# Attention over 2048 keys: two more pairs of heads taken one head at a time, and column products cut into four array-column groups

## The chip, the cores and the metric

The kernel runs on the eight cores of one Trainium2 chip, as one launch. Every core computes 512 of the 4096 tokens (four cores per batch element) and needs nothing from the others. The metric is the device time of the slowest core in microseconds (us). Engines: TensorE (PE, with its weight loads listed apart as PEld), VectorE (DVE), ScalarE (ACT), GpSimd (POOL) and SyncE (SP), which issues DMAs.

## The reference

```python
def _L0_attn_ref(x, Wq, Wk, Wv, Wo):          # H = 16 heads, D = 16
    q, k, v = split_heads(x @ Wq), split_heads(x @ Wk), split_heads(x @ Wv)
    qc = q - q.mean(axis=-1, keepdims=True)
    kc = k - k.mean(axis=-1, keepdims=True)
    cov = jnp.einsum('bhsd,bhtd->bhst', qc, kc) / D
    var_comp = jnp.var(q, axis=-1, ddof=1)[..., :, None] * jnp.var(k, axis=-1, ddof=1)[..., None, :] / D
    attn = jax.nn.softmax(cov + var_comp, axis=-1)
    out = jnp.einsum('bhst,bhtd->bhsd', attn, v)
    return out.transpose(0, 2, 1, 3).reshape(b, s, e) @ Wo

x = _layernorm(x + _L0_attn_ref(x, Wq, Wk, Wv, Wo))
x = _layernorm(x + _L0_ffn_ref(x, ...))       # 256 -> 1024 -> 1024 -> 1024 -> 256, silu gate, two gelus
```

x is (2, 2048, 256). The feed-forward part is not touched by the change.

## The kernel before

**The data.** Each centred query and key feature is split into three bf16 parts (high, middle, low), so that bf16 products reach f32 accuracy. A head has 18 rows of such features (16 features, the variance, and an edge row that carries the maximum). Two heads are a pair p (0 to 7), its heads are side 0 and side 1. `Q[p % 3][side]` and `K[p % 3][side]` hold a head's rows in three slots: 54 "heavy" rows and 54 "light" ones. Side 0 has its heavy rows on partitions 0 to 53, side 1 on 64 to 117.

**Row products (L782 to L799, `row_unit`).** For the softmax each query needs its maximum over the keys. A unit makes two blocks of 128 queries x 512 keys from the heavy rows alone and puts them side by side into half of `ps_row`. For a pair in `ALONE` both blocks are of one head (they lie on the same array rows); for the others one block is of side 0 and one of side 1 (different array rows). A pair has 16 units, the layer 128. VectorE reduces each unit (L621, `part_max`), after the last of a head or pair it makes the negative maximum in two bf16 parts (L628 to L632), and SP writes these into an edge row of Q (L348, `store_max`). `MAXIMA` lists which heads' maxima are made after which unit, and for which quad they are needed.

**Column products (L801 to L815, `column`).** 128 keys x 512 queries from all rows (108 or 118 of them), with the maximum already in the sum, into one of three banks `ps_col`. ScalarE takes the exponential into `probs` (L513). Four columns are a quad g (0 to 63, eight per pair); e is 0 to 3 within it. For a pair in `ALONE` a quad is of one head; for the others two columns of each side.

**Sums (L817 to L827, `sum_keys`).** For each of a quad's four columns one f32 product with V (17 columns: the head's 16 and the ones of the denominator), each on its own group of 32 array columns, accumulating in `ps_sum`. The four stand in four partition groups. An f32 product is two matmul records, so a quad has eight. When a head (`ALONE`) or a pair ends, ScalarE copies `ps_sum` to `acc[n]` (L488); `SUMS` lists these.

**Turns (L829 to L844, `turn`).** Four small f32 products per `acc[n]` add the groups and turn them to queries x features, into `ps_row`. They can only start when all units are done. `TURN_SLOT` spreads them over positions (g, e) from `TAIL`, the quad in which units end; `T_SLOT` places the transposes of the first heads.

**The order on TensorE.** 14 units are issued during the projections. Then, per column e of quad g: the column, the units due (`UNITS_BEFORE`, at least half a unit per column and more where a maximum is needed `LEAD` units ahead), at e = 2 the sums of quad g - 1, then turns. In the first six columns three warm-up products follow each (L741).

```python
for _k in range(4 * QUADS):
    _ahead += max([1 / 2] + [(min(unit + 1 + LEAD, UNITS) - _ahead) / (4 * quad - _k) for _, _, unit, quad in MAXIMA if 4 * quad > _k])
    UNITS_BEFORE.append(min(UNITS, int(_ahead + 1e-6)))
```

In before this gives 14 units ahead of quad 0, 38 ahead of quad 8, then two per quad, and 128 at quad 53.

**Loads.** A pair's rows come back from DRAM in twelve DMAs (L303 to L313, `load_rows`): per tensor and side two for the heavy rows and one for the light. Pair p + 3 can be loaded once the exponentials of pair p are done; SP issues these DMAs and those of `store_max` in one hand-written order (L376 to L383). Meanwhile GpSimd moves the feed-forward weights in 22 chunks. ScalarE looks at 12 of these chunks in 24 steps between exponentials (L523, one each seven columns from column 48, `LOOK_AT`).

## Time and profile before

| | us |
|---|---|
| median of 3 runs | 357.07 (355.23 to 358.09) |
| the profiled execution | 358.06 |
| its span, core 7 | 356.1 |
| its other cores | 343.1 to 351.6 |
| TensorE busy on core 7 | 332.0 |
| VectorE busy | 227.2 |
| ScalarE busy | 224.7 |

The span of a core goes from its first to its last instruction. The profiled execution's time is 2.0 us more than the span of its slowest core. TensorE's busy time is the union of overlapping records. A matmul's recorded duration contains its way through the array, so the step from one start to the next tells what it costs in a row of others, and the duration does not.

### The profile page before, as it was taken

The page shows a single profiled execution, that of the slowest core. Times are in us where ns is not written, and L with a number is a line of the kernel's source. Part 1 is how long each engine was busy: PE and PEld are TensorE (multiplying, and loading weights), DVE is VectorE, ACT ScalarE, POOL GpSimd, SP SyncE. Part 2 cuts the span into 40 slices and gives each one's busy share as a digit, 9 for nine tenths or more (in the row PEclk, how much of TensorE's full clock was granted, in tenths as well). Part 3 has the DMA queues.
Part 4 walks back from the last instruction along what each step waited for, and adds up shares of the span by engine and source line. Part 5 has one row for each costly group of instructions (what it writes and reads, how often), then busy time and mean ns, then how long its engine had stood idle before and what let it go on. Part 6 is the DMA issues. An engine that isn't in the chain of part 4 may idle for free.

```text
span 356.1 us, 4594 instructions; the slowest of 8 cores (343.1 to 356.1 us)
## 1 busy us (share of the span) xinstructions
PE 332.0 (93%) x1697; PEld 154.1 (43%) x1697; DVE 227.2 (64%) x302; ACT 224.7 (63%) x438; POOL 45.6 (13%) x80
## 2 busy tenths in 40 slices
PE   5997799999799989999999999989979999999994
PEld 3343365322122222222222222443457888888884
DVE  3875269999788888888888888961155721211225
ACT  1686013567578888889889888758665643324343
POOL 9438000101111211111111121100000000000000
PEclk9899679999999999999999999989999999999999
DMA  7666840187766666857668646610000000000001
GB/s 190 210 205 122 239 124 7 20 202 193 209 188 187 181 181 183 256 161 191 181 168 231 179 131 157 197 60 1 2 4 2 0 0 2 0 0 2 0 1 59
DMA packets 22398, 41.17 MB, mean 116 GB/s; under 512 B 7654, under 2 KB 13582, under 8 KB 22374
## 3 DMA queue, kind: packets, MB, share of 16 engines
q0 software_dynamic: 7200, 23.98, 23.9%
q1 hardware_dynamic: 15174, 16.87, 17.0%
q8 instruction: 15, 0.25, 0.3%
q14 instruction: 9, 0.07, 0.1%
HBM read 24.32 MB, written 4.95 MB: 82 GB/s over the span
## 4 chain that ended last, share of the span: by engine, by line
PE 66%; DMA 12%; DVE 10%; SPq 6%; ACT 4%; issue 1%; ACTq 0%
PE ps_row L931 20%; PE ps_col L814 13%; PE ps_sum L825 12%; PE ps_row L797 9%; DVE part_max L621 7%; PE ps_col L777 4%; DMA Q<-q_rows 4%; DMA Q<-max_part 3%; PE ps_col L751 2%; SPq L312 2%; DMA x_in<-in_x_keys 2%; PE ps_col L931 2%; PE ps_row L841 1%; SPq L313 1%; SPq L311 1%
## 5 line engine op out<-in xcount | busy, mean ns | idle before, releaser
L621 DVE TENSOR_REDUCE part_max<-ps_row 128x2 f32<-128x1024 f32 x128 | 150.2, 1219 | 32.8 <-PE ps_row L797 32.8
L513 ACT ACTIVATE probs<-ps_col 128x512 f32<-128x512 f32 x256 | 138.9, 599 | 36.2 <-PE ps_col L814 31.4
L814 PE MATMUL ps_col<-Q,K 108*128 108x512 bf16 (+1 forms) x256 | 89.7, 388 | 4.0 <-DMA Q<-max_part 3.6
L825 PE MATMUL ps_sum<-probs,V 128*17 128x512 f32 x512 | 68.2, 605 | 0.7 <-ACT probs L513 0.7
L797 PE MATMUL ps_row<-K,Q 54*128 54x512 bf16 x256 | 55.9, 407 | 8.1 <-DMA K<-k_rows 4.8
L931 PE MATMUL ps_row<-hid,weights 128*128 128x512 f32 x256 | 59.9, 397 | 0.0
L814 PEld LDWEIGHTS ps_col<-Q,K 108*128 108x128 bf16 (+1 forms) x256 | 22.5, 105 | 76.2 <-ACT probs L513 48.9
L931 PEld LDWEIGHTS ps_row<-hid,weights 128*128 128x128 f32 x256 | 48.4, 189 | 11.3
L710 DVE TENSOR_TENSOR hid<-raw,hid 128x512 fp32r<-128x512 f32 x24 | 16.5, 688 | 48.6 <-ACT hid L572 48.5
L797 PEld LDWEIGHTS ps_row<-K,Q 54*128 54x128 bf16 x256 | 15.5, 111 | 50.6 <-issue 29.2
L571 ACT ACTIVATE raw<-ps_row,scale 128x512 f32<-128x512 f32 x16 | 11.0, 689 | 37.9 <-PE ps_row L931 37.9
L751 PE MATMUL ps_col<-x_in,w_c 128*128 128x512 f32 x40 | 19.5, 643 | 2.4 <-DMA x_in<-in_x_keys 2.4
L433 POOL DMA_DIRECT2D w_stage<-in_ffn_h x16 | 8.4, 528 | 102.4 <-DMA weights<-w_stage 102.4
L777 PE MATMUL ps_col<-w_in,x_in 128*128 128x256 f32 x64 | 19.6, 455 | 0.0
L480 ACT ACTIVATE V<-ps_col 128x512 f32<-128x512 f32 x8 | 4.7, 593 | 21.7 <-PE ps_col L777 21.7
L777 PEld LDWEIGHTS ps_col<-w_in,x_in 128*128 128x128 f32 x64 | 13.7, 224 | 7.1 <-issue 3.9
L825 PEld LDWEIGHTS ps_sum<-probs,V 128*17 128x17 f32 x512 | 8.5, 95 | 15.5 <-ACT probs L513 10.3
L523 ACT ACTIVATE low_junk<-weights 128x512 bf16<-128x512 uint16 x24 | 15.1, 630 | 0.0
L751 PEld LDWEIGHTS ps_col<-x_in,w_c 128*128 128x128 f32 x40 | 8.0, 204 | 12.8 <-issue 10.1
L931 PE MATMUL ps_row<-x1T,weights 128*128 128x512 f32 x56 | 13.2, 397 | 0.0
L405 POOL DMA_DIRECT2D weights<-w_stage x22 | 11.6, 528 | 11.4 <-DMA w_stage<-in_ffn_w 11.1
L841 PEld LDWEIGHTS ps_row<-group_sum,acc 128*128 128x128 f32 x56 | 9.3, 198 | 8.4 <-issue 7.6
(99 smaller groups left out, 240.2 us busy)
## 6 DMA issues: line engine op xcount, KB each, us to landing
weights<-w_stage POOLq DMA_DIRECT2D x22, 512.0 KB, 5.8
w_stage<-in_ffn_h POOLq DMA_DIRECT2D x16, 512.0 KB, 4.8
K<-k_rows SPq DMA_DIRECT2D x16, 216.0 KB
k_rows<-stage SPq DMA_DIRECT2D x8, 384.0 KB, 6.5
w_stage<-in_ffn_w POOLq DMA_DIRECT2D x6, 512.0 KB, 6.0
K<-k_rows SPq DMA_DIRECT2D x16, 144.0 KB
x_in<-in_x_keys SPq DMA_DIRECT2D x4, 512.0 KB, 8.6
K<-k_rows SPq DMA_DIRECT2D x16, 72.0 KB
```

The lines of the kernel that those rows point to most:

```text
L405: pool.dma_start(weights[n][:, :, :].rearrange("p c o -> p (c o)")[:, lo:lo + CHECK].bitcast(F32), w_stage[i][:, :]).then_inc(w_landed[i], ...
L513: nc.scalar.activation(probs[g % 2][:, e, :], ps_col[(4 * g + e) % CRING][:, :], ACT.Exp).then_inc(exp_done, 1)
L523: nc.scalar.activation(low_junk[:, :], low_half(k // 2, slice(k % 2 * CHECK // 2, (k % 2 + 1) * CHECK // 2)), ACT.Copy, accum_out=low_sum[ ...
L621: nc.vector.reduce_max(dst, src, AX_X).then_inc(row_free, 1)
L710: nc.vector.tensor_tensor(dst[:, 1, o, :], raw[o % RAW][:, :], dst[:, 0, o, :].bitcast(F32), ALU.subtract).then_inc(lo_done, 1)
L751: ins = nc.tensor.matmul(ps_col[i % CRING][:, :], w_c[w][:, kc, tile * P:(tile + 1) * P], x_in[:, c, kc, :], start=(kc == 0), stop=(kc == ...
L777: ins = nc.tensor.matmul(ps_col[i % CRING][:, j * E:(j + 1) * E], x_in[:, c, kc, first + j * P:first + (j + 1) * P], w_in[2][:, kc, :], st ...
L797: ins = nc.tensor.matmul(ps_row[:, at:at + BANK], Q[p % SLOTS][side][rows, tile:NQ:QT], K[p % SLOTS][side][rows, c * BANK:(c + 1) * BANK], ...
L814: nc.tensor.matmul(ps_col[k % CRING][:, :], K[p % SLOTS][side][rows, tt * P:(tt + 1) * P], Q[p % SLOTS][side][rows, :], start=True, stop=T ...
L825: ins = nc.tensor.matmul(ps_sum[32 * e:32 * e + VD, :], V[:, tt, 2 * (g // 8) + side, :], probs[g % 2][:, e, :], start=(g == first), stop= ...
L841: ins = nc.tensor.matmul(ps_row[:, j * BANK + hs[0] * VD:j * BANK + (hs[-1] + 1) * VD], acc[n][:, j * P:(j + 1) * P], chosen, start=True, ...
L931: ins = nc.tensor.matmul(dst, *pair(c, r), start=(c == 0 and r == 0), stop=(c == chunks - 1 and r == 1))
```

## The change

- `ALONE` becomes (0, 1, 2): pairs 1 and 2 are taken head by head too. Their 32 units hold two blocks of one head, their quads are of one head, and there are two more maxima and two more sums (11 instead of 9).
- `LEAD` becomes 8. The units issued ahead of quad 8 are then 33, ahead of quad 14 they are 48, ahead of quad 24 they are 72; from there two per quad, and 128 at quad 52.
- A column product becomes four, of 32 keys each, on the four groups of 32 array columns, with the same 512 queries.
- The order up to `TAIL` (now 52): two columns, the units due for both, in the first half of the quad the sums of the quad before, then the other two columns and their units. From there column, units, at e = 2 the sums; turns and transposes stand at e = 0, 1 and 3 only. 28 turn steps now lie in 16 slots of quads 52 to 57 (20 in 18 before), and 12 in 10 slots of quads 60 to 63 (12 in 14).
- Loads: heavy rows have semaphores apart from light ones. SP issues all heavy rows of a pair's K and Q first, then the light ones; a unit waits for heavy rows alone, the first column of a head for the light keys, `store_max` for the light query rows.

```diff
-ALONE = (0,)
+ALONE = (0, 1, 2)
-FIRST_LEAD, LEAD = 14, 6
+FIRST_LEAD, LEAD = 14, 8
...
-_first = [(g, e) for g in range(TAIL, QUADS - 6) for e in range(4) if (g, e) >= (TAIL, 2)]
-_then = [(g, e) for g in range(QUADS - 4, QUADS) for e in range(4)][2:]
+_first = [(g, e) for g in range(TAIL, QUADS - 6) for e in (0, 1, 3) if (g, e) >= (TAIL, 2)]
+_then = [(g, e) for g in range(QUADS - 4, QUADS) for e in (0, 1, 3)][2:]
...
-T_SLOT = {(QUADS - 5, _j): _j for _j in range(QT)}
+T_SLOT = {(QUADS - 5, 0): 0, (QUADS - 5, 1): 1, (QUADS - 5, 3): 2, (QUADS - 4, 0): 3}
...
+            def load_pair(eng, p):
+
+                for side in range(2):
+                    load_heavy(eng, p, side, False, k_heavy[p % SLOTS])
+                    load_heavy(eng, p, side, True, q_heavy[p % SLOTS])
+                for side in range(2):
+                    load_light(eng, p, side, True, q_light[p % SLOTS])
+                    load_light(eng, p, side, False, k_light[p % SLOTS])
...
-                while p < PAIRS - SLOTS and 8 * (p + 1) < MAXIMA[n][3] - 2:
+                while p < PAIRS - SLOTS and 8 * (p + 1) < MAXIMA[n][3] - LEAD // 2:
                     sp.wait_ge(exp_done, 32 * (p + 1))
-                    load_rows(sp, p + SLOTS, False)
-                    load_rows(sp, p + SLOTS, True)
+                    load_pair(sp, p + SLOTS)
...
-                nc.tensor.matmul(ps_col[k % CRING][:, :], K[p % SLOTS][side][rows, tt * P:(tt + 1) * P], Q[p % SLOTS][side][rows, :],
-                                 start=True, stop=True).then_inc(col_ready, 1)
+                for quarter in range(0, P, 32):
+                    ins = nc.tensor.matmul(ps_col[k % CRING][quarter:quarter + 32, :],
+                                           K[p % SLOTS][side][rows, tt * P + quarter:tt * P + quarter + 32],
+                                           Q[p % SLOTS][side][rows, :], start=True, stop=True)
+                ins.then_inc(col_ready, 1)
...
-            for g in range(QUADS):
+            def side_work(g, e):
+                for n, j in TURN_SLOT.get((g, e), ()):
+                    turn(n, j)
+                if (g, e) in T_SLOT:
+                    transpose_heads(0, T_SLOT[(g, e)])
+
+            for g in range(TAIL):
+                for half in range(2):
+                    for e in (2 * half, 2 * half + 1):
+                        column(g, e)
+                        if 4 * g + e < WARM_COLUMNS:
+                            keep_warm(WARM_COLUMN, ps_sum)
+                    for _ in range(UNITS_BEFORE[4 * g + 2 * half], UNITS_BEFORE[4 * g + 2 * half + 2]):
+                        row_unit(next(units))
+                    if half == 0 and g:
+                        sum_keys(g - 1)
+            for g in range(TAIL, QUADS):
                 for e in range(4):
                     column(g, e)
-                    if 4 * g + e < WARM_COLUMNS:
-                        keep_warm(WARM_COLUMN, ps_sum)
                     for _ in range(UNITS_BEFORE[4 * g + e], UNITS_BEFORE[4 * g + e + 1]):
                         row_unit(next(units))
-                    if e == 2 and g:
+                    if e == 2:
                         sum_keys(g - 1)
...
+                    side_work(g, e)
```

## Rows read from the trace of the kernel before

**Rows 1.** The head of the page: each engine's busy time.

```profile
PE 332.0 (93%) x1697; PEld 154.1 (43%) x1697; DVE 227.2 (64%) x302; ACT 224.7 (63%) x438; POOL 45.6 (13%) x80
```

**Rows 2.** The cores' spans and granted TensorE clocks (share of 2.4 GHz), two of eight.

```profile
core 3: 351.6 us, clock 0.980
...
core 7: 356.1 us, clock 0.975
```

**Rows 3.** Timeline of TensorE in the middle: start us, length us, engine, line, operation, tiles, count.

```profile
151.28 0.41 PE L797 MATMUL ps_row<-K,Q 54*128 54x512 bf16 x2
151.61 0.60 PE L814 MATMUL ps_col<-Q,K 108*128 108x512 bf16 x2
152.15 0.41 PE L797 MATMUL ps_row<-K,Q 54*128 54x512 bf16 x2
152.49 0.39 PE L814 MATMUL ps_col<-Q,K 118*128 118x512 bf16 x1
152.81 1.05 PE L825 MATMUL ps_sum<-probs,V 128*17 128x512 f32 x8
153.80 0.39 PE L814 MATMUL ps_col<-Q,K 118*128 118x512 bf16 x1
```

**Rows 4.** Stretch 135 to 180: length, each engine's busy time (records), clock, DMA share, GB/s.

```profile
135.00:180.00 45.00, 45.00 (x255) 10.51 (x254) 37.99 (x38) 39.90 (x84) 6.29 (x12) 1.00 0.68 198
```

**Rows 5.** Timeline of ScalarE and VectorE in the middle: looks, exponentials, reductions back to back.

```profile
151.87 0.62 ACT L523 ACTIVATE low_junk<-weights 128x512 bf16<-128x512 uint16 x1
...
152.49 1.56 ACT L513 ACTIVATE probs<-ps_col 128x512 f32<-128x512 f32 x3
...
156.34 3.48 DVE L621 TENSOR_REDUCE part_max<-ps_row 128x2 f32<-128x1024 f32 x3
```

**Rows 6.** Timeline of TensorE, quad 0, and the first column of quad 8.

```profile
62.19 0.39 PE L814 MATMUL ps_col<-Q,K 108*128 108x512 bf16 x1
...
63.39 0.62 PE L797 MATMUL ps_row<-K,Q 54*128 54x512 bf16 x2
63.94 0.39 PE L814 MATMUL ps_col<-Q,K 108*128 108x512 bf16 x1
...
93.45 0.61 PE L814 MATMUL ps_col<-Q,K 108*128 108x512 bf16 x2 [2.14 <-DMA Q<-max_part]
```

**Rows 7.** Timeline of TensorE, quads 52 to 63: sums, turns (L841) and columns.

```profile
221.42 1.05 PE L825 MATMUL ps_sum<-probs,V 128*17 128x512 f32 x8
...
224.81 0.62 PE L841 MATMUL ps_row<-group_sum,acc 128*128 128x17 f32 x4
225.27 0.38 PE L814 MATMUL ps_col<-Q,K 118*128 118x512 bf16 x1
...
226.66 1.05 PE L825 MATMUL ps_sum<-probs,V 128*17 128x512 f32 x8
227.64 0.40 PE L841 MATMUL ps_row<-group_sum,acc 128*128 128x17 f32 x2
227.89 0.38 PE L814 MATMUL ps_col<-Q,K 118*128 118x512 bf16 x1
228.10 0.29 PE L841 MATMUL ps_row<-group_sum,acc 128*128 128x17 f32 x2
228.24 0.38 PE L814 MATMUL ps_col<-Q,K 108*128 108x512 bf16 x1
...
232.69 0.47 PE L814 MATMUL ps_col<-Q,K 108*128 108x512 bf16 x1 [1.43 <-DMA Q<-max_part]
...
255.68 1.05 PE L825 MATMUL ps_sum<-probs,V 128*17 128x512 f32 x8 [0.69 <-ACT probs L513]
```

**Rows 8.** SP's first issue for pair 4 (timeline), last landing (chain), TensorE's waits for loads.

```profile
116.61 0.28 SPq L311 DMA_DIRECT2D K<-k_rows  x1
...
125.23 6.95 DMA Q<-q_rows
...
PE ps_row L797 <- DMA Q<-q_rows: 1.2, 2, 1.0
```

More of the change, by code:

```diff
@@ L273, in build_layer @@
         stored = [sem(f"stored{s}") for s in range(len(ITEMS))]
[L274 to L276 removed]
+        q_first, k_first = sem("q_first"), sem("k_first")
+        first_q_heavy = [sem(f"first_q_heavy{i}") for i in range(SLOTS)]
+        first_q_light = [sem(f"first_q_light{i}") for i in range(SLOTS)]
+        k_heavy = [sem(f"k_heavy{i}") for i in range(SLOTS)]
+        k_light = [sem(f"k_light{i}") for i in range(SLOTS)]
+        q_heavy = [sem(f"q_heavy{i}") for i in range(SLOTS)]
+        q_light = [sem(f"q_light{i}") for i in range(SLOTS)]
         row_ready, row_free = sem("row_ready"), sem("row_free")
@@ L301, in store_count, with side_rows, load_heavy, load_light @@
             return 1 if kind == "F" else (2 if which == "Q" else KC)
-        def load_rows(eng, p, q):
-            for side in range(2):
-                (tile, h), landed = divmod(2 * p + side, HT), first_landed[p] if q and p < SLOTS else slot_landed[p % SLOTS]
-                first_heavy = (q_heavy_landed if q else k_heavy_landed) if p == 0 and side == 0 else landed
-                heavy, light = HEAVY_AT[side], LIGHT_AT[side]
-                dst, rows, first, then = (Q[p % SLOTS][side], q_rows, 2, 1) if q else (K[p % SLOTS][side], k_rows, 0, 0)
-                own = rows[tile, :, h]
-                eng.dma_start(dst[heavy:heavy + HR, :], own[:, first]).then_inc(first_heavy, DMA)
-                eng.dma_start(dst[heavy + HR:heavy + HEAVY_ROWS, :], own[:, then:then + 2]).then_inc(first_heavy, DMA)
-                eng.dma_start(dst[light:light + LIGHT_ROWS, :], own).then_inc(landed, DMA)
+        def side_rows(p, side, q):
+            tile, h = divmod(2 * p + side, HT)
+            return (Q[p % SLOTS][side], q_rows[tile, :, h]) if q else (K[p % SLOTS][side], k_rows[tile, :, h])
+        def load_heavy(eng, p, side, q, landed):
+            dst, own = side_rows(p, side, q)
+            at, first, then = HEAVY_AT[side], 2 if q else 0, 1 if q else 0
+            eng.dma_start(dst[at:at + HR, :], own[:, first]).then_inc(landed, DMA)
+            eng.dma_start(dst[at + HR:at + HEAVY_ROWS, :], own[:, then:then + 2]).then_inc(landed, DMA)
+        def load_light(eng, p, side, q, landed):
+            dst, own = side_rows(p, side, q)
+            at = LIGHT_AT[side]
+            eng.dma_start(dst[at:at + LIGHT_ROWS, :], own).then_inc(landed, DMA)
+        def k_heavy_count(p):
+            return (HEAVY_LOADS * (2 * (p // SLOTS + 1)) - (HEAVY_LOADS if p % SLOTS == 0 else 0)) * DMA
         def wait_stored(eng, items):
@@ L337, in store_item, with load_keys @@
                         sp.dma_start(k_rows[which, VAR_ROW, :, :, c * BANK:(c + 1) * BANK], src[32 * c:32 * c + HT, :, :]).then_inc(stored[s], DMA)
+            def load_keys(eng, p):
+                for side in range(2):
[3 more added lines that the diff above has]
+            def load_pair(eng, p):
+                for side in range(2):
+                    load_heavy(eng, p, side, False, k_heavy[p % SLOTS])
+                    load_heavy(eng, p, side, True, q_heavy[p % SLOTS])
+                for side in range(2):
+                    load_light(eng, p, side, True, q_light[p % SLOTS])
+                    load_light(eng, p, side, False, k_light[p % SLOTS])
             def store_max(n):
@@ L342, in store_max @@
                 sp.wait_ge(max_ready, n + 1)
-                if n == 0:
-                    sp.wait_ge(first_landed[0], (SIDE_LOADS - HEAVY_LOADS) * DMA)
+                if p < SLOTS:
+                    sp.wait_ge(first_q_light[p], 2 * DMA)
+                else:
+                    sp.wait_ge(q_light[p % SLOTS], 2 * (p // SLOTS) * DMA)
                 for side in sides:
@@ L425, in _ @@
             for p in range(SLOTS):
-                load_rows(pool, p, True)
+                for side in range(2):
+                    load_heavy(pool, p, side, True, q_first if p == 0 and side == 0 else first_q_heavy[p])
+                for side in range(2):
+                    load_light(pool, p, side, True, first_q_light[p])
             pool.wait_ge(max_landed[1], MAX_PARTS * DMA)
@@ L810, in column @@
                         pe.wait_ge(max_landed[n], len(sides) * MAX_PARTS * DMA)
+                        pe.wait_ge(k_light[p % SLOTS], 2 * (p // SLOTS + 1) * DMA)
                 if k >= CRING:
```

28 lines of the change are left out of this document (12 added, 16 removed).

## Prediction

> **What bounds the kernel now.** I read the page's head first, where TensorE is busy for 332 of 356 us [rows 1], then the cores' spans, then the timeline of TensorE. The reader should see that core 7 sets the time: it is the last by 4.5 us, at the lower clock of the two shown [rows 2]. The change touches the attention from the first column product (62.19) to the last sum (255.68) [rows 6, 7]. I count this stretch in quads of four column products; quad 0 starts at 62.19.
>
> In the middle every quad takes 2.84 us, and TensorE has no gap [rows 3, 4]. Starts are the measure, since recorded durations overlap. Two columns in a row take 0.54, a lone column before the sums 0.32, a row unit of both heads 0.33 to 0.34, the eight sum passes 0.99 [rows 3]; with the lone column at 153.80 that is 0.33 + 0.54 + 0.34 + 0.32 + 0.99 + 0.32 = 2.84. I set a bare column at 0.22, as the first of a turned pair shows (227.89 to 228.10) [rows 7]. So a column before an operation that uses the array in another shape costs 0.10 more. Between a column and a turn, both of the full shape, there is no such cost: 0.21 and 0.14 [rows 7]. The type changes there from bf16 to f32, so type is not what costs; shape is. Six shape changes lie in a quad of before. ScalarE and VectorE stand at 89% and 84% [rows 4], so both are covered, but thinly.
>
> **The column product in four.** The eight sum passes are four products side by side in groups of 32 array columns: alone each would need two passes of some 0.43, 3.4 us in all, and they take 0.99 [rows 3]. Four bf16 products of 32 keys stream as much per product as the 128-key one. I take 0.23 for the four together. Bounds: 0.21 (one stream), and 0.85 (one after another), which the sums speak against. Since they have the sums' shape, sums to column costs 0.87 instead of 0.99 and column to sums 0.24 instead of 0.32; a column before a row unit stays dear at 0.33.
>
> **The order in the quad.** It becomes column, column, unit, sums, column, column, unit: 0.23 + 0.33 + 0.335 + 0.87 + 0.23 + 0.33 + 0.335 = 2.66, with four shape changes. That is 0.19 below 2.84. Part of it is given back. The fourth column's exponential ends about 0.64 us into the next quad and the sums wait for it; they could start at 0.89. A look at the weights (0.61 on ScalarE) [rows 5] that falls right behind the third exponential moves this by 0.61, so the sums wait 0.4. There are four such looks in quads 24 to 51. A copy of the sums at the same place (0.49) costs 0.3 once a pair. VectorE needs 2 x 1.13 (three reductions in 3.48, the last of them whole at 1.22) [rows 5] in 2.66 and stays covered; if that cover were gone, each unit would cost 1.13.
>
> **Heads alone in pairs 1 and 2.** Two blocks of one head lie on the same array rows and run one after another: such a unit takes 0.55 against 0.335 [rows 6], and an additional one in the same half 0.43. 32 units change, +0.215 each. In return fewer units stand before quad 8, since only one head's maxima are needed there: 33 are issued by then where there were 38, both counts with the 14 ahead of quad 0. In before VectorE set that stretch, with three units in each quad, 3 x 1.13 = 3.39 a quad, and then 2.1 us passed on the maxima's DMA [rows 5, 6].
> - Quads 0 to 13, before: 62.19 to 93.45, and six quads of 2.84, is 48.3. After: six columns with warm products. Two columns with their six warm products take 1.20 in before (62.19 to 63.39), so three warm products some 0.33; they have the full shape, and each such column costs 0.33 + 0.33 + 0.10 = 0.76; with their units, 4.15 and 4.5 for quads 0 and 1. Twelve quads of 2.66 + 2 x 0.215 = 3.09, and five additional units at 0.43, is 39.2. Units in a row sometimes wait for VectorE: 0.9. Sum 48.8, **+0.5**. VectorE's 34 x 1.13 = 38 is covered.
> - Quads 14 to 23, 24 units: 26.6, four additional units 0.9, waits 1.0: 28.5, against 28.4 and 1.2 us of waits for loads of query rows, one of them ending at 132.2 [rows 8]: **-1.1**.
> - Quads 24 to 51: 28 x 2.66 = 74.5, waits on exponentials 1.7 + 1.2, waits on loads (below) 1.2: 78.6, against 79.5 + 0.3: **-1.2**.
>
> **Loads and queues.** A pair's twelve DMAs take SP 9.4 us (116.6 to 126.0) and the last lands at 132.2, 15.6 us after the first [rows 8]. Now the eight heavy ones go first and a unit waits for these alone: about 5.7 us of issue and 4 to 6 to landing. With a lead of 8 the first unit of a new pair comes a quad earlier, some 10.7 us after the slot is free. I take 0.4 for each of pairs 5 to 7; the bounds are 0 and 1.5. On SP the maxima of the next pair stand behind the loads; these have four quads, where the store and landing need about 8 us. What a late load stops is the whole TensorE queue, sums and columns.
>
> **The tail.** From quad 52 no units remain. In before its first column is issued 1.2 us before the sums at 221.42, and the last sums start at 255.68: 35.5 us [rows 7]. A quad with four turns is 2.6 = 0.98 for the sums, 0.25 for the first turn, three columns at 0.21 with three turns at 0.14, and 0.32. 2.6 us of it are the wait on the last pair's maxima (ends 232.69), and 0.8 is half the granted clock behind it. With a lead of 8 this wait has one quad more and goes. The turns, however, keep the full shape while the columns around them have left it. Each turn now has a shape change on both sides: column 0.33, turn 0.28 (bounds 0.25, as the first turn behind the sums, and 0.34). Three slots remain per quad: 3 x 0.61 + 0.24 + 0.87 = 2.94. And there are more turns: two more heads alone make 28 steps where there were 20 in quads 52 to 57, in 16 slots; an additional step costs 0.22 (0.46 for two against 0.25) [rows 7]. 2.4 (quad 52) + 5 x 2.94 + 12 x 0.22 + 2.2 (58) + 2.94 (59, transposes) + 2.6 (60) + 3 x 2.94 + 0.4 = 36.6, and 0.5 more until the last exponential lets the last sums start: 37.1 against 35.5: **+1.6**. The exponentials' chain (about 2.2 a quad) is covered by this; without turns it would be the bound.
>
> **The sum.** +0.5 - 1.1 - 1.2 + 1.6 = -0.2: span 355.9. The profiled execution took 358.06 with a span of 356.1 [rows 2], 1.0 above the median of 357.07; so against the median I predict **357.0** (356.9 rounded). Cores without core 7's 3.2 us of waiting and slow clock in the tail lose up to 4 or 5 us; core 3 would come from 351.6 to some 356 [rows 2], about level with core 7, which is why the time can't follow a gain on core 7 alone.
>
> **Two pages of the Trainium skill.** "TensorEngine Tiling (Array Packing)", Restrictions and Gotchas, says that column tiling excludes the fast weight load. "TensorE: Matmul & The Clock Gate", LDWEIGHTS, gives columns / 1.2 ns: four loads of 32 would be 107 ns by that page, an estimate. Hidden behind a column of the same shape it is free, and the sum is the one above; where a column follows a unit it would lie open, and that is the rival below. The rows of the sums, of 17 columns, show no such cost.
>
> **Rivals.**
> 1. *A turn costs no shape change.* Then columns and turns in the tail stay at 0.22 and 0.14, a quad is 2.2, the tail 30.4 and core 7 at 350, with its neighbours about 351: the time is 351.5. It is decided by the start of a column behind a turn: 0.14 or over 0.2. Against it: the sums before a turn show 0.98 (226.66 to 227.64) and not 0.87 [rows 7]. Chance 0.22.
> 2. *Weight loads lie open.* Columns of the sums' shape can't prefetch across a change, and have four loads. If each of three entries a quad costs 0.05 to 0.1 more: 52 x 0.2, up to +10; taken +6: 363. For it: a unit before a column already shows 0.12 above its stream [rows 3]. Chance 0.13.
> 3. *TensorE's instructions come too slowly.* A quad has 32 records now and 56 after. The sums bring 16 in 0.99, 62 ns each [rows 3]; at 52 ns a quad is 2.9: +0.25 in some 40 quads, 367. Against it: sixteen records start within bursts, so it is no proven floor. Chance 0.12.
> 4. *Loads come late*, 1.5 to 2.5 us in each of three pairs: 361. Chance 0.08.
> 5. *My forecast*, 353 to 361. Chance 0.45.
>
> A measurement can tell about 1% (353.5 to 360.6). Faster by more: rival 1 but for 0.02: 0.2. Slower by more: rivals 2 and 3, half of 4, 0.02 of my own: 0.31. Same: the rest, 0.49. The range that leaves out no more than 2 in 10 is 350.5 to 366: it cuts a tenth below and the far part of rivals 2 and 3.
>
> **What will show it.** Right: columns in fours of starts a few ns apart, 0.23 to the next; a quad of 2.66 to 2.75 in the middle; 3.09 before quad 14; no wait at quads 8 and 56; quads of 2.9 to 3.4 with turns. Wrong: a column of over 0.3 beside its like, a quad in the middle over 2.8, or turns at 0.14.

## The result and the profile after

| | before | after |
|---|---|---|
| median, us (of 10 executions each, on one chip) | 355.9 | 360.8 |
| lowest | 354.5 | 359.5 |
| profiled execution, us | 358.06 | 361.08 |
| its span | 356.1 | 359.3 |

The ratio is 1.013 (95%: 1.009 to 1.018). The change makes the kernel 1.3% slower. I had forecast no change, at 357.0. The time lies inside the range of 350.5 to 366, but 360.77 is past the 360.6 that I had named as the upper end of "same", so a change came where none was forecast.

In some executions of every kernel, with or without the change, the cores of one die or of both show a lower granted clock and the time is some per cent longer; the medians of times count these, the ratios do not, and where too few others are left no ratio is given.

The head of the page of after, and the cores that answer to [rows 2]:

```profile
PE 333.9 (93%) x2481; PEld 164.1 (46%) x2481; DVE 228.1 (63%) x308; ACT 225.1 (63%) x440; POOL 45.7 (13%) x80
```

```profile
core 3: 355.4 us, clock 0.986
...
core 7: 359.3 us, clock 0.989
```

TensorE has 784 matmul records more and is busy 1.9 us longer than in [rows 1]. Core 7 came from 356.1 to 359.3, core 3 from 351.6 to 355.4. To see where, I cut each core's trace at the starts that the prediction used: the first column product of quads 0, 14, 24 and 52, and the start of the last sums. These are medians over the eight cores, with core 7 in brackets, in us; medians of stages need not add up to that of the end.

```
                    start   quads 0-13    14-23         24-51         52 to last sums   behind   end
before              57.9    47.9 (48.3)   28.8 (29.7)   80.3 (80.0)   32.8 (35.5)       100.5    349.9 (356.1)
after               57.3    49.6 (49.6)   30.9 (30.9)   78.3 (78.7)   37.6 (37.6)       101.5    355.6 (359.3)
predicted, core 7   62.2    48.8          28.5          78.6          37.1              100.5    355.9
```

One stage is shorter and four are longer: +1.7, +2.1, -2.0, +4.8, +1.0. All eight cores of after agree to 0.02 us in quads 0 to 13 and in the tail, so I take these two stages to be set by the order of the instructions and not by loads or the clock.

**The middle.** The timeline of TensorE in after, columns as in [rows 3]:

```profile
148.25 0.62 PE L848 MATMUL ps_col<-Q,K 118*32 118x512 bf16 x8
148.80 0.41 PE L829 MATMUL ps_row<-K,Q 54*128 54x512 bf16 x2
149.14 0.62 PE L848 MATMUL ps_col<-Q,K 108*32 108x512 bf16 x8
149.69 0.41 PE L829 MATMUL ps_row<-K,Q 54*128 54x512 bf16 x2
150.02 1.05 PE L861 MATMUL ps_sum<-probs,V 128*17 128x512 f32 x8
150.89 0.62 PE L848 MATMUL ps_col<-Q,K 118*32 118x512 bf16 x8
```

Two columns of four products each take 0.55, as long as two whole ones in [rows 3]; the sums take 0.87 before a column where they took 0.99. From one quad's columns to the next it is 148.25 to 150.89 = 2.64. The four starts of a column are 7 ns apart, and the next column starts 0.22 after the first (150.893 to 151.113 in the trace's own starts).

**A quad with a third unit.** Of quads 0 to 13 six have a third unit (one of them is quad 1, the other five lie in quads 2 to 13), of quads 14 to 23 four. The quad from 65.92 to 69.83, counted from sums to sums:

```profile
65.92 1.05 PE L861 MATMUL ps_sum<-probs,V 128*17 128x512 f32 x8
66.79 0.62 PE L848 MATMUL ps_col<-Q,K 108*32 108x512 bf16 x8
67.34 1.05 PE L829 MATMUL ps_row<-K,Q 54*128 54x512 bf16 x4
68.32 0.61 PE L848 MATMUL ps_col<-Q,K 108*32 108x512 bf16 x8
69.28 0.62 PE L829 MATMUL ps_row<-K,Q 54*128 54x512 bf16 x2 [0.34 <-DVE part_max L652]
69.83 1.05 PE L861 MATMUL ps_sum<-probs,V 128*17 128x512 f32 x8
```

It takes 3.91 against 3.06 for a quad without one, so the unit costs 0.85 and not 0.43. Two units stand together (x4). The unit behind them starts 1.94 us after the first of the two, and has waited 0.34 for VectorE by then.

**The tail.** From sums to sums the quads with the first turns are 3.49 to 3.74; in before they were 2.4 to 2.85 but for those with the wait on the last pair's maxima. The rows answer to those from 226.66 on in [rows 7]:

```profile
227.05 1.03 PE L861 MATMUL ps_sum<-probs,V 128*17 128x512 f32 x8
227.91 0.39 PE L848 MATMUL ps_col<-Q,K 118*32 118x512 bf16 x4
228.23 0.62 PE L877 MATMUL ps_row<-group_sum,acc 128*128 128x17 f32 x4
228.78 0.40 PE L848 MATMUL ps_col<-Q,K 108*32 108x512 bf16 x4
229.11 0.40 PE L877 MATMUL ps_row<-group_sum,acc 128*128 128x17 f32 x2
229.44 0.40 PE L848 MATMUL ps_col<-Q,K 108*32 108x512 bf16 x4
...
230.54 1.03 PE L861 MATMUL ps_sum<-probs,V 128*17 128x512 f32 x8
```

One turn step is two records. From a column to a turn it is 0.32 or 0.33, where it was 0.21. From one turn step (x2) to a column it is 0.33, where it was 0.14. So a turn costs about 0.1 more ahead of it and 0.19 more behind it.

**Behind the attention.** The chain that ended last has a piece in after that nothing in the profile explains; the timeline shows it among the eight transposes behind the branch:

```profile
268.22 1.80 issue
```

```profile
270.02 0.27 PE L984 MATMUL ps_row<-ident,x 128*128 128x128 f32 x1 [1.80 <-issue]
```

In before these transposes run without a gap, once the first has started. In after all eight cores have the stop, of 0.6 to 1.85 us. The queue of instructions in the profile's page grew from 15 packets to 22:

```profile
q8 instruction: 22, 0.36, 0.4%
```

**What TensorE waits for**, the first rows of its waits on core 7 (line, releaser, us in total, times, longest):

```profile
PE ps_row L829 <- DVE part_max L652: 4.5, 12, 0.6
PE ps_sum L861 <- ACT probs L544: 3.4, 10, 0.4
...
PE ps_row L829 <- DMA Q<-q_rows: 1.2, 2, 0.8
```

### The profile page after: what moved, and what is told of

The parts are those of the page before. It is cut to its first block, busy times and chain, and to the rows that moved or that the text cites. A ratio compares the mean times of both kernels' runs of the same rounds, so it can differ in the third digit from the quotient of the medians.

```text
span 359.3 us, 6184 instructions; the slowest of 8 cores (351.5 to 359.3 us)
## 1 busy us (share of the span) xinstructions
PE 333.9 (93%) x2481; PEld 164.1 (46%) x2481; DVE 228.1 (63%) x308; ACT 225.1 (63%) x440; POOL 45.7 (13%) x80
## 4 chain that ended last, share of the span: by engine, by line
PE 71%; DVE 8%; DMA 7%; ACT 6%; SPq 4%; issue 3%; ACTq 0%
PE ps_row L978 20%; PE ps_sum L861 14%; PE ps_col L848 12%; PE ps_row L829 10%; DVE part_max L652 6%; PE ps_col L782 4%; DMA Q<-q_rows 3%; PE ps_row L877 3%; PE ps_col L808 3%; ACT probs L544 3%; DMA x_in<-in_x_keys 2%; PE ps_col L978 2%; SPq L313 2%; SPq L314 1%; DMA K<-k_rows 1%
## 5 line engine op out<-in xcount | busy, mean ns | idle before, releaser
L848 PE MATMUL ps_col<-Q,K 118*32 118x512 bf16 (+1 forms) x1024 | 82.8, 383 | 0.1
L861 PE MATMUL ps_sum<-probs,V 128*17 128x512 f32 x512 | 67.1, 597 | 3.4 <-ACT probs L544 3.4
L829 PE MATMUL ps_row<-K,Q 54*128 54x512 bf16 x256 | 61.6, 403 | 8.3 <-DVE part_max L652 4.5
L848 PEld LDWEIGHTS ps_col<-Q,K 118*32 118x32 bf16 (+1 forms) x1024 | 26.4, 95 | 58.0 <-ACT probs L544 28.7
L829 PEld LDWEIGHTS ps_row<-K,Q 54*128 54x128 bf16 x256 | 16.8, 113 | 54.2 <-issue 32.3
L861 PEld LDWEIGHTS ps_sum<-probs,V 128*17 128x17 f32 x512 | 9.7, 95 | 19.2 <-ACT probs L544 10.5
L808 PE MATMUL ps_col<-w_in,x_in 128*128 128x256 f32 x64 | 17.8, 423 | 0.0
L808 PEld LDWEIGHTS ps_col<-w_in,x_in 128*128 128x128 f32 x64 | 12.7, 207 | 6.3 <-issue 3.5
L494 ACT ACTIVATE sq<-ps_col 128x512 f32<-128x512 f32 x10 | 6.0, 595 | 12.2 <-PE ps_col L782 11.8
L695 DVE RECIPROCAL rden<-ps_row 128x32 f32<-128x32 f32 (+2 forms) x3 | 0.9, 291 | 19.6 <-PE ps_row L877 19.6
```

The lines of the kernel that those rows point to most:

```text
L808: ins = nc.tensor.matmul(ps_col[i % CRING][:, j * E:(j + 1) * E], x_in[:, c, kc, first + j * P:first + (j + 1) * P], w_in[2][:, kc, :], st ...
L829: ins = nc.tensor.matmul(ps_row[:, at:at + BANK], Q[p % SLOTS][side][rows, tile:NQ:QT], K[p % SLOTS][side][rows, c * BANK:(c + 1) * BANK], ...
L848: ins = nc.tensor.matmul(ps_col[k % CRING][quarter:quarter + 32, :], K[p % SLOTS][side][rows, tt * P + quarter:tt * P + quarter + 32], Q[p ...
L861: ins = nc.tensor.matmul(ps_sum[32 * e:32 * e + VD, :], V[:, tt, 2 * (g // 8) + side, :], probs[g % 2][:, e, :], start=(g == first), stop= ...
```

## Experiments on the tail: the shape, or the number of turns

I had two readings of the tail's 4.8 us: each turn is now a change of shape on both sides (the prediction's), or there are simply more turns and fewer slots.

**tail_whole.** From quad 52 on a column is one product of 128 keys again; the turns and their slots stay.

```diff
+                width = 32 if g < TAIL else P
-                for quarter in range(0, P, 32):
+                for quarter in range(0, P, width):
...
```

> The changed kernel with column products of 128 keys again from quad 52 on, where turns stand between columns; everything before quad 52 as changed. Theory S (shape): the tail, 37.6 us from the first column of quad 52 to the last sums, is long because each turn has a change of array shape on both sides. Then a quad with three slots is 3 x 0.36 + 0.32 + 0.98 = 2.4, held to some 2.55 by the exponentials, and 2.9 to 3.0 with the additional steps: the tail is 33 to 33.5, and nothing else moves. Rival N (number): the tail is long because 8 more turn steps stand in fewer slots; then it stays above 36.5.

Measured: 352.75 us (median of 5; profiled 352.37, where after has 361.08). Before, run beside it, came to 353.11 at its lowest, so this one edit takes the kernel back to about before's time. The tail falls from 37.6 to 32.4, a quad with turns from 3.49 to 2.82 and at the end from 3.31 to 2.62. The other stages up to the tail move by 0.3 at most.

```profile
225.26 1.05 PE L862 MATMUL ps_sum<-probs,V 128*17 128x512 f32 x8
226.25 0.39 PE L849 MATMUL ps_col<-Q,K 118*128 118x512 bf16 x1
226.48 0.52 PE L878 MATMUL ps_row<-group_sum,acc 128*128 128x17 f32 x4
226.84 0.38 PE L849 MATMUL ps_col<-Q,K 108*128 108x512 bf16 x1
```

A column to a turn is back at 0.23, two turn steps (x4) to a column at 0.36 instead of 0.55, with as many turns as in after. The shape costs 5.2 of the tail. The greater number costs next to nothing by itself: 32.4, where the three cores of before with no wait in the tail take 32.25.

**turn_quarters.** The other way to have one shape: the turns are cut in four too, and the tail's columns stay in four.

```diff
-                ins = nc.tensor.matmul(ps_row[:, ...], acc[n][:, j * P:(j + 1) * P], chosen, ...)
+                for q in range(0, P, 32):
+                    ins = nc.tensor.matmul(ps_row[q:q + 32, ...], acc[n][:, j * P + q:j * P + q + 32], chosen, ...)
```

> The changed kernel with each turn cut into four products of 32 queries, on the same array-column groups as columns and sums, so no shape changes in quads 52 to 63 but for the four transposes. Theory S: the tail falls from 37.6 to between 32.5 and 34.5, although a turn now has eight records instead of two. Rival N: it stays above 36.5, or gets longer if records (88 in a quad with three slots of one step) are what counts: over 38.

Measured: 354.39 us (median of 4; profiled 352.55). The tail is 28.95, shorter than the 32.5 to 34.5 that I had expected, and a quad at the end is 2.18. That is the pace of ScalarE's exponentials: ten in a row take 5.69 us there. Two turn steps, now 16 records, to the next column are 0.12 to 0.13:

```profile
228.09 0.28 PE L878 MATMUL ps_row<-group_sum,acc 128*32 128x17 f32 x16
228.22 0.39 PE L848 MATMUL ps_col<-Q,K 108*32 108x512 bf16 x4
228.43 0.30 PE L878 MATMUL ps_row<-group_sum,acc 128*32 128x17 f32 x16
```

The tail is 3.5 shorter than in tail_whole, yet the time is not: what lies behind the last sums is 103.35 where tail_whole has 100.5. That is the next question.

## Behind the last sums: a program that got longer

**code_shift.** The arithmetic is after's. The branch that is not taken gets a group of 32 more warm products. With their weight loads these are 64 instructions, by which the taken branch lies further on in the program.

```diff
+                if whole:
+                    keep_warm(32, ring[0])
```

> The changed kernel with 64 more instruction records in the branch of the feed-forward part that is not taken, so that the taken one lies 64 further on. Nothing that runs is different. Theory C (code): in the changed kernel all eight cores stop for some 1.8 us between transposes behind the branch, with no engine to wait for, while a 16 KB transfer of instructions runs; where that falls depends on the place of the taken branch. Shifted, the stop goes and the stretch behind the last sums falls from 101.0 to 103.1 (eight cores) by 1.5 to 2 us. Rival: it is a wait on VectorE's normalised rows or the clock, and stays.

Measured: ratio to before 1.007 (0.999 to 1.015; median of 12 359.97, lowest 357.07). As a time this can't be told from after's 1.013 (1.009 to 1.018). In the trace the part behind the last sums is 99.2 where after has 101.5, and the stages before it are the same to 0.4. None of its cores has the stop. Without it the part is 1.3 below before's 100.5, and why it is shorter still than in before no run here shows. The transposes of core 1 run through between the first pair (261.51) and the last:

```profile
262.77 0.38 PE L986 MATMUL ps_row<-ident,x 128*128 128x128 f32 x2
...
263.10 0.38 PE L986 MATMUL ps_row<-ident,x 128*128 128x128 f32 x2
```

In turn_quarters, whose program is longer again, the stop is there and larger, 2.3 to 2.85 on all eight cores; on core 7:

```profile
257.86 0.59 PE L772 MATMUL ps_row<-warm 128*128 128x256 bf16 x2 [2.35 <-issue]
```

So the stop goes with the place of the code and not with the work around it, and it is worth some 2 us. It does not go with the amount of code. The next experiment, whole_columns, has 16 matmul records and one instruction packet more than before (x1713, 16 packets), and all its cores stop, for 1.1 to 1.9 us:

```profile
263.43 0.37 PE L985 MATMUL ps_row<-ident,x 128*128 128x128 f32 x1 [1.31 <-issue]
```

The longer programs of pairs_together (21 packets) and best_pairs (23) never stop. whole_columns has 768 matmul records and six packets of 16 KB fewer than after, a whole number of packets, and stops at the same transposes. That it is the loading of one of these pieces of instructions is the reading that fits, but it is not shown: on core 7 of after the only DMA packet from 266 to 271 is one of 16 KB on the instruction queue, at 267.3, and TensorE runs on to 268.2 before it stops. I didn't see the fetch itself end the stop.

## The column product and the order, apart

**whole_columns.** After with one product of 128 keys everywhere: the new order, heads alone, lead and loads without the split.

```diff
+                width = P
-                for quarter in range(0, P, 32):
+                for quarter in range(0, P, width):
...
```

> The changed kernel with every column product of 128 keys in one, order, heads and loads as changed. Theory S: the middle (quads 24 to 51) goes from 78.3 to about 80.5, as a quad is 2.64 + 0.1 (one more shape change, sums to column at 0.98); the tail falls from 37.6 to 33 to 33.5; quads 0 to 13 lose 1 us or so around the warm products and stay within 1 of 49.6. Rival: the split is worth the whole 0.2 per quad of the middle, then the middle is 84.

Measured: 359.2 us (median of 4; profiled 357.91). The middle quad is 2.74, quads 24 to 51 take 80.6, the tail 32.4. With the new order the split is worth 0.10 a quad, one change of shape; the order by itself is worth another 0.10 against before's 2.84:

```profile
151.26 0.61 PE L849 MATMUL ps_col<-Q,K 118*128 118x512 bf16 x2
151.80 0.41 PE L829 MATMUL ps_row<-K,Q 54*128 54x512 bf16 x2
152.14 0.61 PE L849 MATMUL ps_col<-Q,K 108*128 108x512 bf16 x2
152.68 0.41 PE L829 MATMUL ps_row<-K,Q 54*128 54x512 bf16 x2
153.01 1.05 PE L862 MATMUL ps_sum<-probs,V 128*17 128x512 f32 x8
154.00 0.60 PE L849 MATMUL ps_col<-Q,K 118*128 118x512 bf16 x2
```

**before_split_to_tail.** The kernel before, and only the split, in quads 0 to 51 (the edit of tail_whole made in before).

> The kernel before with one thing changed: column products in four up to quad 52, whole behind it. Order, heads, lead and loads as before. Theory S: where TensorE sets the quad it falls from 2.84 to 2.66 with no order changed, since column 3 and the sums now share a shape with column 2, and no exponential stands ahead of the sums, so no waits of 0.4 at looks. Quads 8 to 51 then take some 118 instead of 126 (core 7 before: six quads, 29.7 and 80.0), quads 0 to 7 stay with VectorE, the tail stays at 32.3 to 33. The time falls by 6 to 8 us, to about 348 against 355 or 356. Rival O: the gain of the middle needs the new order; then it stays within 2 us of before.

Measured: 355.81 us (median of 12), ratio 0.998 (0.990 to 1.007), where I had expected 6 to 8 us less than before. A quad without a wait is 2.63 in before's own order; the new order brings nothing to it. But the gain doesn't reach the end. On core 4, the last, six of quads 14 to 43 take 3.3 to 4.8 from sums to sums, and its waits for DMAs are these:

```profile
PE ps_col L816 <- DMA Q<-max_part: 4.4, 4, 1.4
PE ps_row L797 <- DMA K<-k_rows: 4.0, 1, 4.0
PE ps_row L797 <- DMA Q<-q_rows: 3.8, 3, 1.7
```

(The wait of 4.0 for K lies ahead of quad 0.) Core 7 of before waits 3.6 for maxima and 1.2 for query rows. This is rival 4's mechanism in the kernel with before's loads: a faster quad reaches loads and maxima before they have landed. In the tail seven of eight cores also wait 0.8 to 2.9 us for the feed-forward weights, which is what the next run shows more of.

**before_split_turns.** The same with the split up to the end and the turns in quarters.

> The kernel before with every column product and every turn in four, order, heads, lead and loads as before. Theory S: as in before_split_to_tail up to quad 51, and the tail, where no shape changes are left, falls from 32.3 to about 29 (28.95 in the changed kernel with split turns): together -10 us, about 345 to 347, unless the load of instructions shows itself behind the last sums, where the stretch takes 98.9 to 100.9 in before. Rival O: the middle needs the new order, so only the tail's 3 us come.

Measured: 352.93 us (median of 5), ratio 0.990 (0.969 to 1.010): as a time it settles nothing, and it is not the 345 to 347 that I had expected. Quads that took 2.63 at the end take 2.24. But the median of the tail is 33.4, no better than before's 32.8: seven of eight cores show one long quad (5.51 on core 4), with a wait of ScalarE of 2.2 to 4.2 us that neither before nor after has, and the eighth waits 3.4 for its maxima. On the core that ended last:

```profile
ACT acc_last L488 <- DMA weights<-w_stage: 3.1, 1, 3.1
```

I come back to this wait with best_pairs.

## Units: how many, and where

**pairs_together.** After with pairs 1 and 2 as in before.

```diff
-ALONE = (0, 1, 2)
+ALONE = (0,)
```

> The changed kernel with pairs 1 and 2 taken together again (ALONE = (0,)), lead of 8 and split columns kept. Theory V: quads 0 to 23 are 4 us longer than before for two reasons, units of one head (+0.215 each on TensorE) and quads with three units, which VectorE sets. Taken together: quads 0 to 13 fall from 49.6 to 46.5 to 47.5 (eight quads of some 3.4 set by VectorE, then 2.65), quads 14 to 23 from 30.9 to 27 to 27.5, the tail from 37.6 to 35.5 to 36.5 (8 turn steps fewer). Rival (the split column is what slows quads 0 to 23): they stay at 49 and 30.5.

Measured: 365.61 us (median of 5; lowest 354.78, profiled 356.48). Quads 14 to 23 take 27.7 and the tail 35.95, both about as expected. Quads 0 to 13 take 51.6, and here I missed: I had expected under 48. The first quads of core 7, from sums to sums, are 4.78, 4.70, 3.52, 3.49, 5.25 and 4.59. The first eight quads hold three or four units each, mostly in twos at the half of a quad, and TensorE waits for VectorE 12 times in this stage, 4.5 us in all. This is the longest wait:

```profile
81.59 0.41 PE L829 MATMUL ps_row<-K,Q 54*128 54x512 bf16 x2 [1.36 <-DVE part_max L652]
```

That is one part of the miss. Another is the clock. Right behind this wait, and behind one of 0.72 that ends at 64.63, TensorE ran at the lower of its two levels (1.2 GHz) for most of a quad; the third number from the end is the granted clock of the stretch:

```profile
64.90:69.30 4.40, 4.36 (x30) 0.88 (x28) 3.16 (x3) 1.73 (x4) 0.54 (x1) 0.61 0.86 242
81.90:86.40 4.50, 4.49 (x32) 0.97 (x30) 3.31 (x4) 1.98 (x4) 1.05 (x2) 0.62 0.44 97
```

These are the quads of 4.70 and 4.59; beside the 3.5 of their neighbours they cost some 2.3 us, an estimate. After has the full clock in this whole stage. So in this order of the work heads alone are worth 2 us in quads 0 to 13, part of it by keeping the clock, and cost 3.2 in quads 14 to 23 and 1.7 in the tail.

**units_after_columns.** After with before's order: each unit behind its own column, sums behind the third.

```diff
-                for half in range(2):
-                    for e in (2 * half, 2 * half + 1):
-                        column(g, e)
-                        ...
-                    for _ in range(UNITS_BEFORE[4 * g + 2 * half], UNITS_BEFORE[4 * g + 2 * half + 2]):
-                        row_unit(next(units))
-                    if half == 0 and g:
+                for e in range(4):
+                    column(g, e)
+                    ...
+                    for _ in range(UNITS_BEFORE[4 * g + e], UNITS_BEFORE[4 * g + e + 1]):
+                        row_unit(next(units))
+                    if e == 2 and g:
                         sum_keys(g - 1)
```

> The changed kernel with the order of before up to quad 51: each column followed by the units due, the sums behind column 2. Heads alone, lead, split and loads as changed. Theory B (bursts): quads with three units take 3.91 and 3.49 in the changed kernel because two stand together and VectorE can only be two behind; spread, they fall to about 3.5 (one head, TensorE) and 3.4 (two heads, VectorE): quads 0 to 13 from 49.6 to 47.5, quads 14 to 23 from 30.9 to 29.5, and the waits of 0.4 at looks go, quads 24 to 51 from 78.3 to 75.5. Rival: heads alone are what costs there, and quads 0 to 23 stay within 0.5.

Measured: 368.17 us (median of 6; lowest and profiled 354.89, with a span of 352.6). By stages: 49.0, 29.5, 74.7 against after's 49.6, 30.9, 78.3, or -0.6, -1.4 and -3.6. From sums to sums a third unit costs 0.63 (3.71 against 3.08) instead of 0.85, and 0.61 in quads 14 to 23 instead of 0.85; the middle quad is 2.63, with neither the 3.06 at a look nor the 3.03 at a copy that after has. With a column behind each unit TensorE waits for VectorE 3 times, 1.0 us in all, where in after it was 12 times and 4.5. Here a third unit goes through without a wait:

```profile
68.71 0.40 PE L848 MATMUL ps_col<-Q,K 108*32 108x512 bf16 x4
69.05 0.62 PE L829 MATMUL ps_row<-K,Q 54*128 54x512 bf16 x2
69.59 0.61 PE L848 MATMUL ps_col<-Q,K 108*32 108x512 bf16 x8
70.14 0.62 PE L829 MATMUL ps_row<-K,Q 54*128 54x512 bf16 x2
```

**looks_moved.** After with every look that falls behind a third column moved by one exponential.

```diff
-LOOK_AT = {48 + 7 * k: k for k in range(2 * LOOKS)}
+LOOK_AT = {48 + 7 * k + (k % 4 == 2): k for k in range(2 * LOOKS)}
```

> The changed kernel with the six looks that stand behind the third exponential of a quad moved behind the fourth. Theory E: the quads of 3.06 at looks (quads 22, 29, 36, 43, 50 and one before) are sums waiting for the fourth exponential, held up by a look; moved, these fall to 2.64 and quads 14 to 51 by 2.0 to 2.5 us; the quads of 3.03 at the copies of sums stay. Rival: the wait moves with the look.

Measured: 358.4 us (median of 2), ratio 1.013 (1.005 to 1.021). The quads of 3.06 are 2.64, those of 3.03 at the copies stay, quads 24 to 51 take 76.35 instead of 78.3, and TensorE's wait for exponentials on core 7 falls from 3.4 to this:

```profile
PE ps_sum L861 <- ACT probs L544: 2.0, 6, 0.4
```

The cause of the long quads is the one predicted. As a time it can't be told from after; the part behind the last sums was 102.6 here.

## A kernel that beats both

**best_pairs.** The split everywhere, turns in quarters, before's order of the work, pairs 1 and 2 together, and after's lead and loads.

> The changed kernel with its loads, its lead of 8 and its split columns, but turns split too, units behind each column as before, and pairs 1 and 2 together again. By what the parts showed: quads 0 to 13 45.5 to 47 (VectorE sets the first eight at 3.4 to 3.7, then 2.63), quads 14 to 23 27, quads 24 to 51 74.7 and waits on loads under 1, tail 28.5 to 29.5, behind the last sums 99. That is some 276 from the first column to the end against 290 in before: -14 us, about 4%. Rival L (loads): at 2.63 a quad the transfers of the next pair come too late even with heavy rows first, and 3 us or more of it are waits.

Measured: 348.58 us (median of 6), ratio 0.975 (0.967 to 0.983). Quads 0 to 13 take 47.7, 14 to 23 26.4, 24 to 51 75.5: all below before. The time is 6 us below that of before beside it, 354.57, and not the 14 that I had expected, since the tail doesn't follow. It is 28.7 and 29.2 on two cores and 35.3 to 37.5 on the other six. On core 7, one of these, a quad takes 8.15 from sums to sums:

```profile
227.51 0.60 ACT L519 ACTIVATE acc_last<-ps_sum 128x512 f32<-128x512 f32 x1 [5.32 <-DMA weights<-w_stage]
```

```profile
228.65 0.62 PE L848 MATMUL ps_col<-Q,K 118*32 118x512 bf16 x4 [5.80 <-ACT probs L544]
```

ScalarE's copy of the sums into acc_last takes the place of a buffer in which GpSimd stages the feed-forward weights, and has to wait until one of the last chunks has left it. The exponentials wait behind the copy, and TensorE behind these. The attention now overtakes the stream of weights. That stream begins only when the second maxima of pair 0 have landed:

```profile
POOL w_stage L464 <- DMA Q<-max_part: 32.9, 1, 32.9
```

**best_heads.** The same with pairs 1 and 2 head by head, and code_shift's group of warm products.

> The same with pairs 1 and 2 head by head as in the change, and with 64 records in the branch not taken, which place the taken one away from a block's end. Theory V: quads 0 to 13 49.0 and 14 to 23 29.5 as in units_after_columns, that is 4 to 5 us more than best_pairs in quads 0 to 23, and equal behind them within 1 us; the time 3 to 5 us above best_pairs. Rival: best_pairs stops for VectorE in its first eight quads long enough that the two are level.

Measured: 348.86 us (median of 4), ratio 0.987 (0.980 to 0.994). Quads 0 to 23 take 78.6 where best_pairs has 74.1, so heads alone cost 4.5 there: 1.3 in quads 0 to 13, where best_pairs has the full clock too, and 3.1 behind. Its cores reach the tail later, and only two of eight then wait for the weights, 0.6 and 3.8 us (the tail is 29.1 in the median). Part of what they lost would have been spent in that wait.

**best_pairs_lead6.** best_pairs with `LEAD = 6` instead of 8.

> best_pairs with a lead of 6 instead of 8. Theory L8: the lead buys time for the maxima's DMA. With 6 the column of quad 8 waits 0.5 to 2 us for it and that of quad 56 1 to 3 us, as in before_split_turns (5.7 and 3.4 for two quads there); loads of the next pair have one quad more, so waits for rows fall. In all +1 to +4 us. Rival: heavy rows first is what took the waits away, and the lead makes no difference.

Measured: two executions, 351.1 and 366.8, so by stages only: 46.1 against 47.7 in quads 0 to 13, 29.8 against 26.4 in quads 14 to 23, 77.9 against 75.5 in quads 24 to 51, and in the tail 33.7 against 35.8. By these medians the lead of 8 costs 1.6 us in quads 0 to 13 and is worth 5.8 in quads 14 to 51. The tail can't be compared: all eight cores wait for the weights in it, 2.7 to 5.2 us.

**best_stream0.** best_pairs with the stream of weights released by the first maxima.

```diff
-            pool.wait_ge(max_landed[1], MAX_PARTS * DMA)
+            pool.wait_ge(max_landed[0], MAX_PARTS * DMA)
```

> best_pairs with GpSimd's stream of feed-forward weights released by the landing of pair 0's first maxima instead of its second ones, some 12 us earlier by best_pairs' trace (SP issues them at 47.6 and 59.9 on core 0). Theory W (in the tail of best_pairs the copy acc_last waits for the last chunks of this stream, 5.3 to 6.9 us on six of eight cores, and nothing else holds the tail): no such wait, quads 52 to the last sums 28.5 to 30 on all cores, everything else as in best_pairs, time 343 to 346. Theory M (the wait is only the last of several, and the maxima or the clock take its place): the tail stays over 33, time 348. Theory C (the earlier stream collides with the loads and stores around quad 0): the first column is later or quads 0 to 13 are longer than 47.7, by 2 us or more.

Measured: 346.41 us (median of 6; profiled 340.72), ratio **0.963** (0.952 to 0.973), the lowest of these kernels. No core waits for the weights, and the tail is 28.09 or 28.1 on all eight, where best_pairs has 28.7 to 37.5. The other stages stay: quads 0 to 13 47.8, 24 to 51 75.4 (14 to 23 27.8 against 26.4). So the wait for the weights alone took what the cheaper quad had gained in the tail; neither the maxima nor the clock takes its place.

**best_stream_free.** The same, released by pair 1's heavy key rows.

```diff
-            pool.wait_ge(max_landed[1], MAX_PARTS * DMA)
+            pool.wait_ge(k_heavy[1], 2 * HEAVY_LOADS * DMA)
```

> The same with the stream released by the landing of pair 1's heavy key rows, some 20 us earlier than in best_pairs, ahead of quad 0 and of the last row store. Theory W: the tail as in best_stream0, no further gain there. Theory C: weight chunks of 512 KB now share the DMA engines with the last stores and the first maxima, whose landing lets the first column start: the start moves from 55.4 to 58 or later and the time is 2 us or more above best_stream0; if the collision costs nothing, the two are equal.

Measured: 347.58 us (median of 4; profiled 343.16), with too few executions for a ratio and not to be told from best_stream0. The tail is the same 28.1 and quad 0 starts at 54.9 in the median (55.6): the collision with the stores that I had expected by theory C costs nothing that shows there. What remains uneven over the cores is the start of quad 0 (52.1 to 61.3) and the waits for a pair's rows.

## Why the prediction was wrong

By its own steps, on core 7 (predicted, measured):

- *The column product in four*, 0.23 to the next: 0.22. *The order in the quad*, 2.66: 2.64. Right. That it is no better than before's order with the same split (2.63 in before_split_to_tail) the prediction hadn't asked.
- *0.4 at four looks, 0.3 at copies*: 0.42 at four and 0.39 at four. Quads 24 to 51: 78.6, 78.7.
- *Heads alone*. **This step failed.** An additional unit was priced at TensorE's own time, 0.43 and 0.22, and the waits for VectorE at 0.9 and 1.0 in all, since "VectorE's 34 x 1.13 = 38 is covered". With its wait the unit measured 0.85 in both stretches: five of them take 4.25 where 3.05 was allowed, four take 3.4 where 1.9 was. Quads 0 to 13 took 49.6 instead of 48.8, quads 14 to 23 30.9 instead of 28.5; the look and the copy of sums in the second stretch, 0.4 each, were in no term either. The cover was reckoned as a sum over 14 quads, while a unit waits until VectorE is done with the unit two before it, and that took 1.94 from the other's start (67.34 to 69.28) however idle the quads beside it were. units_after_columns, with as many units but a column behind each, gets 2.0 of this back.
- *Loads*: two waits of 1.2 together, as taken for three pairs. Right; the other cores wait 0 to 1.5 for rows.
- *The tail*, 37.1: 37.6. The change of shape at each turn is right (tail_whole, turn_quarters), and rival 1 with it is refuted. Its size is a little more than taken: the turn before a column is 0.33 where 0.28 was taken. The Trainium skill ("TensorEngine Tiling (Array Packing)", Key Properties) says that a change of tiling mode, unlike one of tile, drains TensorE. The trace agrees in that each change costs time, 0.10 ahead of a turn and 0.19 behind it.
- *Behind the last sums*, taken as unchanged: +2.2 on core 7, +1.0 in the median. **This term was missing.** It is the stop among the transposes. code_shift, with still more code, takes it away, and whole_columns has it with hardly more code than before: it comes from where the code lies. What ends it stays open.
- *The sum*. **This step was wrong in kind.** It went by core 7's own tail of 35.5, with 3.2 us of wait and slow clock in it, and so credited the tail with +1.6 where the median core pays +4.8. The last sentence of that step, that the other cores lose 4 or 5, was the better forecast of the tail, where core 3 lost 5.4. That core 3's "some 356" came out at 355.4 is luck in part: its quad 0 started 4.2 earlier, which hid 2.3 more in quads 14 to 23 and 2.5 more behind the last sums. Of eight cores that all lose as much, one is always late. Core 7's start, 59.7 instead of 62.2, hid 2.5 of the misses.

The misses on core 7 add up: +0.8 + 2.4 + 0.1 + 0.5 + 2.2 - 2.5 = +3.5, and 355.9 + 3.5 = 359.4, where the span is 359.3. The prediction's own tail sum gives 36.7 and not 36.6, which changes nothing.

Of the other rivals, 2 (weight loads lie open) is refuted at the entries that it names: from a unit to a column in four it is 0.34 (148.80 to 149.14), as to a whole one in whole_columns (151.80 to 152.14), and from the sums 0.87. Rival 3 (instructions too slow) wanted a quad of 2.9, and it is 2.64. The Trainium skill ("TensorEngine Tiling (Array Packing)", Restrictions) says that column tiling disables the fast weight load; no run here shows a cost of that. Rival 4 doesn't occur in after beyond the waits allowed for; it does in before_split_to_tail.

## What to carry to other kernels

Count the changes of shape in a loop and its tail alike: a column cut to the shape of the sums paid 0.1 us ahead of each turn that kept the old shape and 0.19 behind it. Going back took 5.2 us off the tail here, and cutting the turns too took 8.7. Where a ring of two buffers couples two engines, check the cover over three uses in a row, not over the stage. Where the faster engine waits for the slower, look at the granted clock behind the wait. Forecast the slowest of eight cores from what the typical core gains or loses, not from the waits of the one that was last in one profile; and when the attention gets faster, look at every stream that was paced to end just ahead of it.

## What the hardware showed that I had not expected

- Four bf16 products of 32 columns start 7 ns apart and take 0.22 together, as one of 128 does, with four weight loads where there was one.
- TensorE stopped for 1.8 us in after, and 2.35 in turn_quarters on core 7, with no semaphore to wait for, among instructions behind a branch. 64 more instructions ahead of them in the branch not taken made the stop go, and a program six 16 KB packets shorter (whole_columns) stopped at the same transposes.
- In pairs_together two waits of 0.72 and 1.36 us for VectorE were each followed by some 4.5 us in which the granted clock was 0.61 or 0.62.
- 16 records of f32 products of 17 columns in quarters pass in 0.12 to 0.13 us, about 8 ns each, so the 62 ns of the sums' records in the prediction was no floor of the sequencer.
